# Causal mask of the row maxima: from an addition on VectorE to a matmul with a unit matrix on TensorE

### Which function is being tuned?

```python
att = jnp.einsum('bhqd,bhkd->bhqk', q, k) / math.sqrt(D)
causal = jnp.tril(jnp.ones((T, T), dtype=bool))
att = jnp.where(causal, att, -jnp.inf)
att = jax.nn.softmax(att, axis=-1)      # takes off each row's maximum
y = jnp.einsum('bhqk,bhkd->bhqd', att, v)
```

### What was edited?

The strip of the mask becomes a constant `mask` of 124 x 4 x 124 (one diagonal block for each head), and a unit matrix `unit` is made beside it. In the 19 tiles that hold a diagonal block TensorE ends the tile with one more matmul, which adds `unit` times `mask` to the last 124 columns of every head of the tile. VectorE then takes the plain maximum of all tiles, with one operation for all heads of a tile.

```diff
...
             qst.append(sb(f"qst{g}", [ROWS + NPART, HG, T], bf16))
         bp_row = sb("bp_row", [TT, DA])
         ident = sb("ident", [128, 128])
-        mask_row = sb("mask_row", [TT, T], bf16)
-        unused = sb("unused", [TT, 2, 4 * TT], bf16)
+        mask = sb("mask", [TT, HG, TT], bf16)
+        unit = sb("unit", [TT, TT], bf16)
         stats = sb("stats", [TT, NT, 6])
         mv = sb("mv", [TT, NT, 2])
         veps = sb("veps", [TT, NT])
...
             for p in range(2 * KC):
                 emit([("x", p)], 0, 0)
             pool.memset(vaug[:, :, :, :], 1.0).then_inc(zeroed, 1)
-            for m, v in ((ident, 0.0), (mask_row, 0.0), (power, -0.5)):
-                pool.memset(m[:, :], v).then_inc(consts, 1)
-            pool.wait_ge(consts, 3)
+            for m, v in ((ident[:, :], 0.0), (mask[:, :, :], 0.0), (unit[:, :], 0.0), (power[:, :], -0.5)):
+                pool.memset(m, v).then_inc(consts, 1)
+            pool.wait_ge(consts, 4)
             pool.affine_select(out=ident[:, :], in_=ident[:, :], compare_op=ALU.not_equal, fill=1.0, base=0,
                                pattern=[[-1, 128]], channel_multiplier=1).then_inc(consts, 1)
 
-            pool.affine_select(out=mask_row[:, T - TT:T], in_=mask_row[:, T - TT:T], compare_op=ALU.is_ge, fill=NEG, base=0,
+            pool.affine_select(out=mask[:, :, :], in_=mask[:, :, :], compare_op=ALU.is_ge, fill=NEG, base=0,
+                               pattern=[[0, HG], [-1, TT]], channel_multiplier=1).then_inc(consts, 1)
+            pool.affine_select(out=unit[:, :], in_=unit[:, :], compare_op=ALU.not_equal, fill=1.0, base=0,
                                pattern=[[-1, TT]], channel_multiplier=1).then_inc(consts, 1)
-            pool.wait_ge(consts, 5)
+            pool.wait_ge(consts, CONSTS)
             for m, v in ((earlier[:, :], 1.0), (every[:, :], 1.0), (before[:, :, :], 1.0),
                          (restart[:, :, :], 1.0), (xrow[:, :, :], 0.0)):
                 pool.memset(m, v).then_inc(route_consts, 1)
...
                         if later(b * (NG * NMX) + n - 1):
 
                             dve.wait_ge(mx_red, b * (NG * NMX) + n - 1)
-                        for e in range(heads):
-                            src = mxb[n % MXB][0:TT, e * w:(e + 1) * w]
-                            top = mxp[:, n // NMX % 2, (h + e) * NT + i, slot:slot + 1]
-                            if k0 + w == (i + 1) * TT:
-                                done = dve.tensor_tensor_reduce(out=unused[:, n % 2, e * w:(e + 1) * w], in0=src, in1=mask_row[:, T - w:T], scale=1.0,
-                                                                scalar=-3.0e38, op0=ALU.add, op1=ALU.max, accum_out=top)
-                            else:
-                                done = dve.tensor_reduce(top, src, AX.X, ALU.max)
-                        done.then_inc(mx_red, 1)
+                        src = mxb[n % MXB][0:TT, 0:heads * w].rearrange("p (e k) -> p e k", e=heads)
+                        tops = mxp[:, n // NMX % 2, :, slot].rearrange("p (e r) -> p e r", r=NT)[:, h:h + heads, i]
+                        dve.tensor_reduce(tops, src, AX.X, ALU.max).then_inc(mx_red, 1)
                     if kind == "mx_row":
                         dve.wait_ge(mx_red, b * (NG * NMX) + (n + 1) * NMX)
                         if later(b * NG + n):
...
                             pe.wait_ge(stack_loaded[g % NG], b * (16 * 6) + 16 * 6 * (g // NG + 1))
                         if later(b * (NG * NMX) + n + 1 - MXB):
                             pe.wait_ge(mx_red, b * (NG * NMX) + n + 1 - MXB)
+                        edge = k0 + w == (i + 1) * TT
                         for e in range(heads):
                             out = mxb[n % MXB][0:TT, e * w:(e + 1) * w]
                             done = nc.tensor.matmul(out, qst[g % NG][0:ROWS, h + e, TT * i:TT * i + TT],
-                                                    kst[g % NG][0:ROWS, h + e, k0:k0 + w], start=True, stop=True)
+                                                    kst[g % NG][0:ROWS, h + e, k0:k0 + w], start=(e == 0),
+                                                    stop=(e == heads - 1 and not edge), skip_group_check=True)
+                        if edge:
+                            out = mxb[n % MXB][0:TT, 0:heads * w].rearrange("p (e k) -> p e k", e=heads)[:, :, w - TT:w]
+                            done = nc.tensor.matmul(out, unit[:, :], mask[:, 0:heads, :], start=False, stop=True,
+                                                    skip_group_check=True)
                         done.then_inc(mx_full, 1)
                     if kind == "mx_turn":
                         pe.wait_ge(row_max, b * NG + n + 1)
...
```

More of the change, by code:

```diff
@@ L30 @@
 GATE_STEPS, PLACE_STEPS = 15, 11
+CONSTS = 7
 assert TT * NT == T and TT <= 128 and HALF <= 512
@@ L1007, in _ @@
             dve.wait_ge(extra_loaded, 16 * 3)
-            dve.wait_ge(consts, 5)
+            dve.wait_ge(consts, CONSTS)
             dve.wait_ge(route_consts, 13)
@@ L1367, in emit @@
                         if a == 0 and n == 0:
-                            pe.wait_ge(consts, 5)
+                            pe.wait_ge(consts, CONSTS)
                         pe.wait_ge(xn_ready, a * NT + 3 * half + 3)
```

### What did one profiled run look like?

The page is one execution under the profiler, slowest core; times in us unless marked ns, Lnnn a source line. Parts: engine busy times, 40 slices in busy tenths (PEclk is TensorE's granted clock), DMA queues, the critical chain, the costliest instruction groups (busy, mean ns, idle before and its releaser), DMA issues.

```text
span 1710.3 us, 33264 instructions
## 1 busy us (share of the span) xinstructions
PE 1515.6 (89%) x10648; PEld 1183.8 (69%) x10648; DVE 1058.5 (62%) x3397; ACT 748.9 (44%) x1560; POOL 837.1 (49%) x928
## 2 busy tenths in 40 slices
PE   6598898997898988988989767889999999999997
PEld 6365474564564654754745425889999999999997
DVE  2376776686677777676776650755565555555554
ACT  1126555554555455455556443333333333333332
POOL 5314435645546546446356352265555544445545
PEclk9679998998998989989989887999999999999998
DMA  3522545635536446446446774356546555455451
GB/s 110 139 67 89 151 105 159 149 104 157 141 100 179 129 116 175 122 120 173 106 130 159 221 231 123 105 183 212 188 161 207 178 166 202 164 192 174 167 203 34
DMA packets 166971, 256.23 MB, mean 150 GB/s; under 512 B 30484, under 2 KB 97998, under 8 KB 166800
## 3 DMA queue, kind: packets, MB, share of 16 engines
q1 hardware_dynamic: 108816, 166.66, 33.3%
q10 hardware_dynamic: 34368, 50.33, 9.3%
q0 software_dynamic: 23616, 37.12, 7.7%
HBM read 173.92 MB, written 75.29 MB: 146 GB/s over the span
## 4 chain that ended last, share of the span: by engine, by line
PE 58%; DVE 10%; issue 10%; DMA 9%; ACT 5%; SPq 4%; POOL 3%; ACTq 1%; DVEq 0%; POOLq 0%
PE yb L1530 14%; PE l1b L1514 14%; PE pab L1350 9%; PE pvb L1462 7%; PE mxb L1418 6%; PE stb L1437 5%; DVE unused L1055 3%; DMA qk_s<-parts 3%; DMA qst<-negp 3%; SPq L595 2%; PE pab L1398 2%; ACT prob L863 1%; PE rb L1479 1%; POOL xs L704 1%; ACT hf L964 1%
## 5 line engine op out<-in xcount | busy, mean ns | idle before, releaser
L863 ACT ACTIVATE prob<-stb 124x496 f32<-124x496 f32 (+2 forms) x832 | 398.9, 505 | 369.2 <-PE stb L1437 347.1
L1055 DVE CUSTOM_DVE_ANT_0 unused<-mxb,mask_row 124x372 bf16<-124x372 f32 (+4 forms) x768 | 351.0, 484 | 78.3 <-PE mxb L1418 75.6
L1418 PE MATMUL mxb<-kst,qst 96*124 96x372 bf16 (+4 forms) x1024 | 314.6, 339 | 73.3 <-DVE mxp L1055 46.3
L1437 PE MATMUL stb<-qst,kst 99*124 99x372 bf16 (+4 forms) x1024 | 309.7, 336 | 51.6 <-ACT prob L863 34.4
L1530 PE MATMUL yb<-w2p,hp 128*128 x2448 | 334.4, 282 | 12.4 <-DVE yo L1305 12.4
L1514 PE MATMUL l1b<-x2T,w1s 128*128 128x384 f32 x1632 | 339.2, 344 | 1.2 <-DVE x2T L1259 1.2
L1530 PEld LDWEIGHTS yb<-w2p,hp 128*128 128x128 f32 x2448 | 319.9, 189 | 23.0 <-issue 22.9
L964 ACT ACTIVATE hf<-l1b,b1c 128x384 f32<-128x384 f32 x272 | 158.2, 582 | 345.8 <-PE l1b L1514 337.5
L1514 PEld LDWEIGHTS l1b<-x2T,w1s 128*128 128x128 f32 x1632 | 277.2, 190 | 1.5 <-DVE x2T L1259 1.4
L1437 PEld LDWEIGHTS stb<-qst,kst 99*124 99x124 bf16 x1024 | 134.3, 141 | 185.2 <-ACT prob L863 102.6
L715 POOL TENSOR_SCALAR_AFFINE_SELECT prob<-prob 124x496 f32<-124x496 f32 x192 | 118.4, 625 | 276.9 <-ACT prob L863 276.3
(11 more groups left out here) (182 smaller groups left out, 1493.9 us busy)
## 6 DMA issues: line engine op xcount, KB each, us to landing
w1s<-ws SPq DMA_DIRECT2D x34, 2048.0 KB, 8.8
qk_s<-parts SPq DMA_DIRECT2D x64, 279.0 KB, 5.3
xg<-xs SPq DMA_DIRECT2D x34, 396.0 KB, 8.2
kst<-qk_s SPq DMA_DIRECT2D x32, 279.0 KB, 3.7
qst<-qk_s SPq DMA_DIRECT2D x32, 279.0 KB, 5.4
wraw<-in_w_all ACTq DMA_DIRECT2D x32, 256.0 KB, 6.0
ws<-whi ACTq DMA_DIRECT2D x32, 256.0 KB, 2.7
ws<-wlo ACTq DMA_DIRECT2D x32, 256.0 KB, 5.0
```

The lines of the kernel that those rows point to most:

```text
L863: act.activation(dst, src, ACT.Exp, scale=DH ** -0.5).then_inc(exp_done, 1)
L1055: done = dve.tensor_tensor_reduce(out=unused[:, n % 2, e * w:(e + 1) * w], in0=src, in1=mask_row[:, T - w:T], scale=1.0, scalar=-3.0e38, o ...
L1418: done = nc.tensor.matmul(out, qst[g % NG][0:ROWS, h + e, TT * i:TT * i + TT], kst[g % NG][0:ROWS, h + e, k0:k0 + w], start=True, stop=True)
L1437: done = nc.tensor.matmul(out, kst[g][:, h, TT * j:TT * j + TT], qst[g][:, h, q0:q0 + w], start=True, stop=True)
```

### How fast was the old version?

| | value |
|---|---|
| median of three runs | 1713.3 us |
| span of the profiled execution | 1710.3 us |
| TensorE matmul busy | 1515.6 us (89%), 10648 instructions |
| VectorE busy | 1058.5 us (62%), 3397 instructions |
| ScalarE busy | 748.9 us (44%) |
| GpSimd busy | 837.1 us (49%) |
| first and last `mx` matmul | 73.8 us, 1008.7 us |

### What did the forecast say?

TensorE's program order was taken to bound the kernel: 33 us of added matmuls stay after absorption, less some 8 us from shorter maxima, sum 25 us, giving 1738 us, between 1710 and 1762.

### What happened to the run time?

Change in run time: +1.3%.

The changed kernel takes 1741.06 us (median of four runs, 1723.91 to 1742.67) against 1712.36 us before: 1.0134 times as long, with a 95% interval of 1.0083 to 1.0184.

The account below looks back on a forecast made before the run.

Parts of the forecast that it names:

- TensorE bounds the stretch: Between 74 and 1009 us TensorE works through one shared program order; the chain of waits is TensorE for 58%, VectorE 10%.
- The price of a mask matmul: On TensorE, 0.1 us for 124 columns with weight load, 0.1 to 0.2 us for wider ones; 608 take 60 to 70 us.
- about half is absorbed: In TensorE's order, new matmuls partly fill gaps where it would have waited anyway; half taken as absorbed, 33 us stay.
- the waits that could absorb the new work: TensorE's stops within 580 us: 108 for ScalarE's exponentials, 58.2 us, and 101 for VectorE's maxima, 54.4 us.
- VectorE gives back 8 us: Shorter maxima on VectorE were to return some 8 us of the kernel's time.
- the 11 us forecast: VectorE's saving from merged heads: 27 instead of 32 operations per group, 0.07 us each, 32 groups, about 11 us.

### Why was the prediction right in its time, and not in every step?

The time that was forecast was 1738 us, and the kernel took 1741.06 us (1.0134 times as long as before, 1.0083 to 1.0184).

**The main cause is the 608 mask matmuls on TensorE.** Added alone, with VectorE's masked maxima left as they were, they took the kernel from 1716.53 to 1737.03 us, 1.0132 times, against 1.0134 for the whole change. Taking only the mask matmuls out of the changed kernel left 1718.78 us, 1.0013 times the kernel before (0.9983 to 1.0043).

**That TensorE bounds the stretch was right.** The chain that ended last was TensorE for 58% before and 63% after. With the mask matmuls left out and 560 matmuls of 16 columns by the unit matrix put into the layers' products instead, where VectorE's maxima don't wait for them, the kernel took even 1773.25 us, so the place in TensorE's order is enough for a loss.

**The price of a mask matmul was mis-sized.** The forecast took 0.1 us for 124 columns with their weight load, and 60 to 70 us in all. It divided by four the 0.39 us that four such score matmuls in a row show in the trace before. That duration runs to the end of the last of them, and the next matmul starts well ahead of this end, 0.22 us after the start of the row (705.91, 706.13), so that one holds TensorE for 0.055 us. The line of that next matmul is:

```profile
706.13 0.30 PE L1437 MATMUL stb<-qst,kst 99*124 99x310 bf16 x1
```

In the trace after, likewise, the next matmul starts 0.06 us after a mask matmul of 124 columns, and 0.21 us after one of 496 columns; the weight load lies under the score matmul ahead. With 0.12 us for 248 columns as an estimate (twice 0.06), that is 512 x 0.06 + 64 x 0.12 + 32 x 0.21, about 45 us. The granted clock was 1.00 in both stretches (700 to 712 us before, 720 to 727 us after), the level of 2.4 GHz. The Trainium skill, "TensorE: Matmul & The Clock Gate", section "Back-to-back issue gap", gives an isolated gap of 134 cycles for 128 columns at 2.4 GHz, 56 ns, and about 81 ns for a sustained stream of such loads and matmuls; the traces agree with the first, behind a score matmul of 372 columns (0.06 us) and in the row of four (0.055 us each).

**That about half is absorbed held, by luck.** The forecast named the waits that could absorb the new work, but took the half without working it out. Of some 45 us, 20.5 us reached the end by the medians of the kernels with the mask matmuls added alone and before (some 23 us by the ratio). The traces with and without mask matmuls agree: when the starts of the same matmuls are set beside each other, the 608 places with a mask matmul are 45.2 us longer in sum, and all the rest is 19.6 us shorter. Part of this is in waits: TensorE's matmuls waited 38.9 us for exponentials without and 21.1 us with the mask matmuls, and 45.4 us and 39.2 us for maxima, together 24.0 us less. These are single traces, and other waits moved too (12.7 to 23.1 us for the loads of the stacked queries). The share is one of the place: the 560 matmuls of 16 columns in the products made their places 66.7 us longer in sum, and the span grew by 56.3 us.

**That VectorE gives back 8 us was wrong.** VectorE did save: 21.8 us of busy time when the merged maxima were taken without any mask matmul, more than the 11 us forecast. A plain maximum of 372 columns is no shorter than a masked one (536 and 534 ns). The merged heads gained 12.2 us, near the forecast; with the masked maxima 768 reads of an accumulator went as well, and how the rest of the saving divides was not separated. But with the merged maxima and no mask matmul the kernel took 1718.78 us against 1716.53 us, and 8 us less lies outside the interval of its ratio (0.9983 to 1.0043): nothing came back. In its trace TensorE's wait for maxima fell by 4.9 us and its wait for exponentials rose by 4.5 us, as if the wait had only changed its name; that this is the reason is read from two single traces. Beside the mask matmuls no return shows either (1.0134 times the kernel before with merged maxima, 1.0132 with masked ones), but there the intervals, some 0.005 to either side, could hide 8 us.

So the forecast fell this close by luck: two misses offset each other, too high a price for the mask matmuls and a return that did not come, and the share absorbed was a guess that held.

### What carries over to other kernels?

Before work moves from an engine with slack to the one that holds the program order, ask whether the freed time lies on a wait that nothing else takes over: here 21.8 us of VectorE's time were worth nothing, and 608 small matmuls cost 20.5 us. Change the freed engine's half alone first; its time tells what the move can bring before its cost. Price a small matmul from start to start, not by its duration (0.22 us shown, 0.06 us taken) nor by the duration of a row (0.39 us shown for four, 0.22 us taken), and look one matmul further than the next: between products only 0.02 of 0.10 us lay ahead of the next start.

### What did the runs show of the hardware that was not expected?

A smaller weight load was dearer. Behind score matmuls with 124 weight columns, the mask product cut to 16 weight columns and 16 moving columns made the kernel 1.0406 times as long as before, while the same 16 moving columns with 124 weight columns made it 1.0099 times. (With 16 weight columns the output has 16 rows; the two were not varied apart.) The load of 124 columns started beside the score matmul ahead of it; the load of 16 columns started 0.25 us after that matmul's start, and these loads show 156.4 us of idle time ahead of them in 550 cases. The Trainium skill, "TensorE: Matmul & The Clock Gate", section "Step-by-step: what each phase is for", says that a weight load is pulled ahead of matmuls under way when their row groups do not conflict or when it goes to the background weight buffer. In the traces the 124-column loads start beside the matmul ahead, and the 16-column loads do not; which of the two conditions the narrow load misses, if it is one of them, stays open.

The price of the same narrow matmul depends on its neighbours. Between a score matmul and an `st` matmul the next start comes 0.03 us after its own. Between products of 260 columns with four-byte operands it comes 0.02 us after, but two products with it take 0.34 instead of 0.24 us, as the time between the product behind it and the next one grows too.
